# First attention: relative terms stored with the head outermost, and one head's terms added by TensorE

**Trace summary.** One profiled execution on the slowest core, in us unless ns is written; L12 is line 12 of the kernel. 1 busy time (PEld: TensorE's weight loads), 2 busy tenths in 40 slices (PEclk: granted clock), 3 DMA queues, 4 the chain that ended last, 5 costly groups with the idle time before them and its releaser, 6 DMA issues. The chain is left out here.

```text
span 4037.4 us, 72945 instructions
## 1 busy us (share of the span) xinstructions
PE 3244.4 (80%) x24437; PEld 1675.9 (42%) x24437; DVE 2296.7 (57%) x3463; ACT 2100.0 (52%) x3805; POOL 1067.9 (26%) x967
## 2 busy tenths in 40 slices
PE   2688778824960499997399999999999999999997
PEld 1223223111330133332166556556556655655653
DVE  6767677755232477776555555555554554555553
ACT  1455555511210166665166666666666666666664
POOL 0000000001420211111245344344444543543541
PEclk7666675656985599999699999999999999999998
DMA  5211111112428111111311111111111111111111
GB/s 188 73 53 49 61 35 55 47 57 49 108 54 45 24 24 25 27 27 40 106 39 51 30 49 50 32 48 40 45 43 38 49 32 45 53 32 44 39 39 38
DMA packets 191921, 199.77 MB, mean 49 GB/s; under 512 B 113781, under 2 KB 120581, under 8 KB 186794
## 3 DMA queue, kind: packets, MB, share of 16 engines
q1 hardware_dynamic: 154218, 193.05, 17.4%
q10 hardware_dynamic: 37344, 1.97, 1.0%
HBM read 99.64 MB, written 28.97 MB: 32 GB/s over the span
## 5 line engine op out<-in xcount | busy, mean ns | idle before, releaser
L2383 POOL TENSOR_TENSOR tr_t<-tr_t 128x512 f32<-128x512 f32 x384 | 488.4, 1272 | 708.7 <-DVE tr_t L2227 708.7
L2390 POOL TENSOR_TENSOR tr_nq<-tr_t,tr_rn 128x512 f32<-128x512 f32 x384 | 392.2, 1042 | 396.6 <-ACT tr_rn L2123 395.0
L1595 DVE TENSOR_REDUCE attn_mp<-attn_ps 128x1 f32<-128x512 f32 (+3 forms) x660 | 395.4, 657 | 162.7 <-PE attn_ps L1446 86.6
L2088 ACT ACTIVATE tr_pr<-tr_ps 128x768 f32<-128x768 f32 x264 | 213.5, 809 | 377.7 <-PE tr_ps L1910 377.4
L2226 DVE TENSOR_TENSOR tr_t<-tr_ps,tr_tab 128x512 f32<-128x512 f32 x384 | 263.5, 686 | 243.5 <-ACT tr_sq L2097 243.5
L1925 PE MATMUL tr_ps<-tr_w,tr_xs 128*128 128x512 f32 x768 | 371.9, 606 | 29.2 <-DVE tr_xs L2254 27.0
L663 ACT ACTIVATE attn_pr<-attn_ps 128x512 f32<-128x512 f32 x512 | 280.8, 598 | 217.2 <-DVE attn_ps L692 208.5
L678 DVE TENSOR_REDUCE attn_mcol<-attn_ps 128x1 f32<-128x1024 f32 x274 | 333.1, 1221 | 103.7 <-PE attn_ps L523 102.8
L2236 DVE TENSOR_TENSOR tr_o<-tr_ps,tr_rd 128x384 f32<-128x384 f32 (+1 forms) x264 | 144.1, 546 | 431.5 <-ACT tr_rd L2113 418.9
L1557 ACT ACTIVATE attn_pr<-attn_ps 128x768 f32<-128x768 f32 (+2 forms) x352 | 300.7, 870 | 167.6 <-PE attn_ps L1479 164.7
L1910 PE MATMUL tr_ps<-tr_qT,tr_kT 64*128 64x96 f32 (+1 forms) x4224 | 302.7, 283 | 0.0
(11 more groups left out here) (259 smaller groups left out, 5149.5 us busy)
## 6 DMA issues: line engine op xcount, KB each, us to landing
tr_v<-tr_va SPq DMA_DIRECT2D x144, 192.0 KB, 2.6
attn_ka<-scratch_kp SPq DMA_DIRECT2D x72, 294.0 KB
tr_v<-tr_va SPq DMA_DIRECT2D x144, 128.0 KB, 2.4
moe_cb<-scratch_combineT SPq DMA_DIRECT2D x32, 512.0 KB
tr_w<-in_w_half SPq DMA_DIRECT2D x12, 1024.0 KB
tr_v<-tr_va SPq DMA_DIRECT2D x48, 256.0 KB, 2.4
scratch_kp<-proj_parts SPq DMA_DIRECT2D x36, 256.0 KB
attn_km<-scratch_kp SPq DMA_DIRECT2D x72, 98.0 KB
```

The source lines that it names most:

```text
L1595: dve.tensor_reduce(dst, src, AX.X, ALU.max).then_inc(maxed, 1)
L2383: pool.tensor_tensor(t12[:, slot, i, 0, :], t12[:, slot, i, 0, :], t12[:, slot, i, 1, :], ALU.add).then_inc(summed, 1)
L2390: pool.tensor_tensor(nq[:, slot, i, :].rearrange("p (h e) -> p h e", e=DH), t12[:, slot, i, 0, :].rearrange("p (h e) -> p h e", e=DH), rn[ ...
```

**Starting point.**

| what | before |
|---|---|
| time, median of 3 | 4042.63 us |
| profiled execution: its time, its span | 4039.16 us, 4037.4 us |
| first score matmul of the stage's pairs, last one | 170.1 us, 807.7 us |
| copies of values released by the pairs of group 1 | 199.83, 230.88, 265.09, 299.28 us |
| whole kernel, busy: PE, DVE, ACT | 3244.4, 2296.7, 2100.0 us |
| VectorE's additions of relative terms, 320 | 205.2 us busy |
| ScalarE's exponentials, 512 | 280.8 us busy, 217.2 us idle before them |

**Computes.**

```python
dist = jnp.clip(jnp.arange(s)[:, None] - jnp.arange(s)[None, :], -128, 128) + 128
rel_pos = rel_emb[dist]
scores = jnp.einsum('bhqd,bhkd->bhqk', q, k)
scores = scores + jnp.einsum('bhqd,qkd->bhqk', q, rel_pos)
attn = jax.nn.softmax(scores / np.sqrt(HEAD_DIM), axis=-1)
local_ctx = jnp.einsum('bhqk,bhkd->bhqd', attn, v)
```

**Modification.**

`rel` gets the head as its outermost index. The additions of head `e == 0` stay on VectorE, which now reads `rel` with its elements side by side; those of head `e == 1` are done by TensorE, by a matmul in fp32 with the identity that accumulates onto the scores in PSUM. The near part of a unit's scores is written last. ScalarE's copies of the windows read and write in another order. Three of the four negations come earlier in ScalarE's list, by one window or one to three units.

```diff
 def adds_until(a):
-    return sum(1 for x in range(a + 1) if near_tiles(x // 4, x % 2))
+    return sum(1 for x in range(a + 1) if (x // 2) % 2 == 0 and near_tiles(x // 4, x % 2))
...
-        rel = st.sb("rel", [P, ST, 3, P, GH])
+        rel = st.sb("rel", [P, GH, ST, 3, P])
...
-                for v, lo, hi in ((1, 0, near[0]), (0, *near), (2, near[1], S)):
+                for v, lo, hi in ((1, 0, near[0]), (2, near[1], S), (0, *near)):
...
+                if e == 1 and near_tiles(J, c):
+                    first, count = near_tiles(J, c)
+                    D_ = first - J + 1
+                    mm = pe.matmul(ps[:, unit % 3, (first - 4 * c) * P:(first - 4 * c + count) * P], ident[:],
+                                   rel[:, 2 * p + e, J, D_:D_ + count, :].rearrange("p d i -> p (d i)"), start=False,
+                                   stop=True, skip_group_check=True)
                 mm.then_inc(qk_done, 1)
...
-                            act.copy(rel[:, lo + 1 - D_:hi + 1 - D_, D_, ii:ii + 8, :].rearrange("p t i h -> p i t h"),
-                                     ps[:, q % 3, 0:8 * (hi - lo) * GH].rearrange("p (i t h) -> p i t h", i=8, h=GH)
+                            act.copy(rel[:, :, lo + 1 - D_:hi + 1 - D_, D_, ii:ii + 8].rearrange("p h t i -> p t h i"),
+                                     ps[:, q % 3, 0:8 * (hi - lo) * GH].rearrange("p (i t h) -> p t h i", i=8, h=GH)
                                      ).then_inc(win_copied, 1)
-                        if w == 3:
+                        if w == 2:
                             negate_rows(g, 0)
-                        elif w == 17:
+                        elif w == 16:
                             negate_rows(g, 1)
...
-                            if near_tiles(J, c):
+                            if e == 0 and near_tiles(J, c):
                                 act.wait_ge(rel_added, GP * ADDS * g + ADDS * p + adds_until(a) + 1)
...
-                            if (p, a) == (0, 27):
+                            if (p, a) == (0, 26):
                                 negate_rows(g, 2)
-                            elif (p, a) == (2, 17):
+                            elif (p, a) == (2, 14):
                                 negate_rows(g, 3)
...
-                dve.tensor_tensor(bank, bank, rel[:, J, D_:D_ + count, :, 2 * p + e].rearrange("p d i -> p (d i)"),
+                dve.tensor_tensor(bank, bank, rel[:, 2 * p + e, J, D_:D_ + count, :].rearrange("p d i -> p (d i)"),
                                   ALU.add).then_inc(rel_added, 1)
...
                             add_rel(g, p, 4 * J)
                             add_rel(g, p, 4 * J + 1)
                             reduce_tile(g, tiles[0])
-                            add_rel(g, p, 4 * J + 2)
-                            add_rel(g, p, 4 * J + 3)
```

More of the change, by code:

```diff
@@ L655, in _ @@
                         for a in range(UNITS0):
-                            J, c = a // 4, a % 2
+                            J, e, c = a // 4, (a // 2) % 2, a % 2
                             unit = UNITS0 * p + a
-                            if near_tiles(J, c):
+                            if e == 0 and near_tiles(J, c):
                                 act.wait_ge(rel_added, GP * ADDS * g + ADDS * p + adds_until(a) + 1)
@@ L682, in add_rel @@
             def add_rel(g, p, a):
-                J, e, c = a // 4, (a // 2) % 2, a % 2
+                J, e, c = a // 4, 0, a % 2
                 near = near_tiles(J, c)
```

**Predicted.** The prediction took the pairs to be bound by TensorE's clock: VectorE's addition chain at full, TensorE itself at half. Saving 3 us in 16 pairs (48 us) plus some 12 us took 4042 to 3982 us, range 3920 to 4065.

**After the run.** New time over old: 0.9833, so faster.

The kernel after takes 3971.88 us (median; 3971.03 to 3974.93), the kernel before 4042.66 us: a ratio of 0.9833 with a 95% interval of 0.9819 to 0.9847, or 71 us less. The forecast was 3982 us.

The account below looks back on a forecast made before the run.

Parts of the forecast that it names:

- The additions left on VectorE would take about 550 ns, and the wait for them would largely go: In the pairs, VectorE's 10 remaining additions, read side by side, fall from 847 to about 550 ns, giving VectorE slack.
- The clock would hold once TensorE is denser: In the pairs, denser TensorE work at full clock should hold it there longer; before, about two thirds is at half.
- A pair would take 26 us at full clock: With 5.3 us of identity matmuls per pair, a pair takes 26 us at full clock, TensorE busy nearly throughout.
- 29 us per pair on average: Average reckoned over the pairs, after a slow start behind the windows: 29 instead of 32 us, 3 us less per pair.
- the sum: Total saving forecast: 48 us from 16 pairs and some 12 us from negations and others, 60 us off 4042.
- The clock, held by the identity matmuls, would decide and bring 48 of the 60 us: In the pairs the clock decides; denser TensorE work holds it at full longer, saving 3 us in 16 pairs, 48 us.
- The negations would bring 12 us: Earlier negations remove waits such as 2.5 us per group, with others some 12 us in all.
- The windows' copies would stay off the path: ScalarE's copies of the windows, reordered by the change, stay off the path; no cost was counted.
- The other side: Clock stays half in pairs, TensorE saturated: 7 us more in each of 16, less 12, 4140 us; slower 0.19.

**Why the prediction was right, and where its reasons were not.**

The main cause of the 71 us is the layout. With the relative terms stored head outermost and nothing else changed, the kernel took 3971.45 us, a ratio of 0.9814 with an interval of 0.9792 to 0.9836, as much as the whole change (0.9833, 0.9819 to 0.9847). With everything but the layout it gained nothing (4042.36 us, ratio 1.0010, 1.0000 to 1.0020). With the layout alone VectorE's addition over 384 elements fell from 847 to 562 ns because its second operand now lies side by side, and ScalarE's wait for additions in the first group's pairs fell from 53.9 to 34.5 us. A higher clock by itself was not the gain: with identity matmuls of zeros added to the kernel before, the clock was 0.93, but the kernel took 4069.85 us, 30 us more, and a pair at full clock took 30.3 us behind additions of 848 ns and the added matmuls; with the layout alone a pair at full clock took 24.5 us. The layout alone raised the clock too, from 0.66 to 0.80; how its gain divides between the shorter additions and the clock was not measured.

- **The additions left on VectorE would take about 550 ns, and the wait for them would largely go.** Right: 566 ns, and ScalarE's wait for them in the first group's pairs fell from 53.9 to 9.8 us.
- **The clock would hold once TensorE is denser.** Right. In the first group's pairs the granted clock rose from 0.66 to 0.98, which is the 2.4 GHz level nearly throughout, with TensorE busy for 3.8 of 4 us. Adding identity matmuls of zeros to the kernel before, with nothing taken away but the near part written last as in the change, raised it to 0.93, so a shorter addition is not needed for it. The Trainium skill, "TensorE: Matmul & The Clock Gate", Part 1, says that the throttled state is the default and that activity releases it. In the pairs the trace agrees with it (0.66 to 0.98).
- **A pair would take 26 us at full clock.** Right: 26.62, from an identity matmul priced by the transformer's fp32 projections at 5.3 us per pair. With head 0's additions on TensorE as well, a pair took 31.0 us or 4.4 us more. TensorE's busy share rose with it from 95 to nearly 100%, so its busy time per pair grew by some 5.5 us, close to the price.
- **29 us per pair on average, for a slow start behind the windows and some time at half clock.** Too cautious: the slow start came, but once up, the clock did not fall before the group's end, and the first group's four pairs took 27.4 us on average (166.9 to 276.6 us). The stage's last score matmul came 77 us sooner, where the sum had 60.
- **The clock, held by the identity matmuls, would decide and bring 48 of the 60 us.** This step failed as the cause of the gain. With layout and negations but no identity matmuls the kernel took 3958.93 us, and its pairs ended at 729.5 us against 730.8 with them. At full clock a pair took 24.5 us without them and 26.6 us with them, so what they hold of the clock they take back. Over the whole kernel they rather cost: added to the layout alone they took it from 3971.45 to 4001.91 us, 10 us of this in the stage and 17 in the transformer (the last point below). In the old layout the move gained nothing (4042.36 us), and TensorE's records for 384 columns there took 904 instead of 562 ns. The prediction saw the step in VectorE's operand and not in TensorE's; its price for the matmul held only because the layout changed too. The Trainium skill, "SBUF — State Buffer", Specifications (TRN2), states that full bandwidth wants at least two accesses within a 16-byte line. The trace agrees on both engines: with a step of 8 fp32 elements, 32 bytes, 847 against 566 ns and 904 against 562 ns.
- **The negations would bring 12 us.** By themselves, with all else as before, right in size (11 us, ratio 0.9972, 0.9959 to 0.9986), although the profiled run of that kernel shows the waits gone and the pairs no shorter. Too small within the change: with the negations put back late there, the kernel took 4001.91 us, 30 us more. A wait of about 3 us left TensorE busy for 1.62 of 4 us, its clock fell to half behind it, and that pair took 33.2 us instead of 26.6.
- **The windows' copies would stay off the path.** Right: 535 ns for 448 elements before and after, although they now read PSUM with a step.
- **The other side, a clock that stays at half through the pairs, 4140 us.** It did not come about in the pairs. Its sum does not come out either: 33 us at half clock and the 10 us that it gives the identity matmuls there make 43 and not 40 us per pair, and so about 4190 us.
- **What no term had.** The transformer took 1978.3 us instead of 1967.4 in the profiled runs, by four stalls of TensorE, 10.5 us together, at matmuls that the diff does not touch. They appear in 5 of the 14 profiled kernels, the 5 whose transformer took 1976 to 1980 us; the other 9 took 1962 to 1967. Those 5 all have identity matmuls in the first attention, but three more kernels with them have no such stalls. The length of TensorE's program changes with these matmuls, and where its code then lies is a possible cause; that was not tested and stays open. The forecast's closeness owes something to luck here: 17 us too little in the stage, and some 11 us of loss elsewhere that was not foreseen.

**What to carry to other kernels.**

When a change alters a layout and moves work at once, price the layout alone first, and price a stepped operand on every engine that reads it: here it was the whole gain, and without it the move was worth nothing. Work added to an engine can hold its clock and still not pay, if it takes as long as the clock gives back. On a TensorE that ran densely at full clock, a wait of 3 us cost 6.6 us here, over twice its length, so waits that were cheap before deserve a second look after.

**What the runs showed of the hardware that was not expected.**

- In the windows the granted clock stays at 0.50, the 1.2 GHz level, although TensorE is busy for 3.93 of 4 us there; with fp32 matmuls of 256 columns added it was busy for 4.00 of 4 us over some 60 us (128 to 188 us) and still at 0.50, and the clock rose only in the pairs. The rule named above, that activity releases the throttle, does not agree with these rows if activity is read as the trace's busy time. What keeps it down there stays open.
- An fp32 moving operand with a step of 8 elements costs TensorE 904 - 562 = 342 ns more per record of 384 columns at full clock, 0.9 ns per column; VectorE pays 847 - 566 = 281 ns for 384 elements, 0.7 ns per element. ScalarE's copies did not pay for their step in PSUM (535 ns for 448 elements either way).
